# Fused embedding, attention and feed-forward: three changes to the order of work within an image

## The edit

In odd slots the first refill goes ahead of both attended products instead of between them, and `attend_rem` follows them directly, ahead of `gates(4)`, the turning of x and `ups(4)`. In even slots GpSimd does the low parts of the hidden layer 4 and 5 ahead of that of x. In the slot with `m_last`, z is turned behind all three scores and the turning of the embedding, and directly ahead of the first tile of probabilities, with `gates(0)` and `ups(0)` behind these. ScalarE and VectorE are ordered to match.

```diff
+    Z_LATE = {"z0": 1, "z1": 2, "h": 0}
+        def place(self, name):
+            return Z_LATE[name] if self.m_last and name in Z_LATE else USES[self.kind].index(name)
...
 # GpSimd, even slot
                 low(3)
-                if s.ahead:
-                    x_lo(n + 1, s.m_par, 0)
                 low(4)
                 low(5)
+                if s.ahead:
+                    x_lo(n + 1, s.m_par, 0)
 # TensorE, odd slot
                 ups(3)
-                attend(n, 0)
                 fills(0)
-                attend(n, 1)
+                for t in range(T):
+                    attend(n, t)
+                if s.last_j:
+                    attend_rem(n)
                 gates(4)
                 if s.ahead:
                     for f in range(DC):
                         transpose_x(n + 1, ...)
                 ups(4)
-                if s.last_j:
-                    attend_rem(n)
                 gates(5)
 # TensorE, even slot
                 scores(n, 1)
-                if s.ff:
-                    for f in range(DC):
-                        transpose_z(m, s.m_last, s.quad - 1, f, ...)
+                if s.ff and not s.m_last:
+                    turn_z()
                 scores(n, 2)
                 if s.ahead:
                     transpose_embedding(1, DC * k + 2, s.use("h"), s.bank("h"))
+                if s.m_last:
+                    turn_z()
+                    transpose_probs(n, 0, s.use("probs0"), s.bank("probs0"))
                 if s.ff:
                     pe.wait_ge(tp_split, s.use("z1") + 1)
                 gates(0)
                 ups(0)
-                transpose_probs(n, 0, s.use("probs0"), s.bank("probs0"))
+                if not s.m_last:
+                    transpose_probs(n, 0, s.use("probs0"), s.bank("probs0"))
 # ScalarE, odd slot
                 squares(n, 1)
+                if s.last_j:
+                    squares_rem(s.quad)
                 tanhs(4)
...
-                if s.last_j:
-                    squares_rem(s.quad)
                 tanhs(5)
 # ScalarE, even slot
-                if s.ff:
+                if s.ff and not s.m_last:
+                    z_hi()
                 for t in range(T + 1):
                     exponentials(n, t)
+                if s.m_last:
+                    z_hi()
+                    probs_hi(0, s.use("probs0"), s.bank("probs0"))
                 tanhs(0)
 # VectorE, odd slot
                 gates(3)
+                fills(0)
                 add_attended(n, s.par, 0)
                 ups(3)
                 add_attended(n, s.par, 1)
-                fills(0)
+                if s.last_j:
+                    add_attended_rem(s.quad, n)
                 gates(4)
 # VectorE, even slot
                 maxima(n, 1)
-                if s.ff:
+                if s.ff and not s.m_last:
+                    z_lo()
                 maxima(n, 2)
                 if s.ahead:
                     add_positions(s.m_par, s.use("h"), s.bank("h"))
+                if s.m_last:
+                    z_lo()
+                    probs_lo(0, s.his("probs0"), s.bank("probs0"))
                 gates(0)
```

More of the change, by code:

```diff
@@ L122, in __init__ @@
             self.hi_end = k * HI_BODY + HI_START[kind] + len(SPLITS[kind])
+        def place(self, name):
+            return Z_LATE[name] if self.m_last and name in Z_LATE else USES[self.kind].index(name)
         def use(self, name):
-            return self.start + USES[self.kind].index(name)
+            return self.start + self.place(name)
         def bank(self, name):
-            return (USE_START[self.kind] + USES[self.kind].index(name)) % 2
+            return (USE_START[self.kind] + self.place(name)) % 2
         def his(self, name):
@@ L591, in even_slot @@
                 low(3)
+                low(4)
+                low(5)
                 if s.ahead:
                     x_lo(n + 1, s.m_par, 0)
-                low(4)
-                low(5)
                 inverse_std_and_shift(1, n, False, 0)
@@ L908, in fills, with turn_z @@
                         fill(j, k + 1, s.use(f"fill{j}"), s.bank(f"fill{j}"))
+                def turn_z():
+                    for f in range(DC):
+                        transpose_z(m, s.m_last, s.quad - 1, f, s.use(f"z{f}"), s.bank(f"z{f}"))
                 scores(n, 0)
                 scores(n, 1)
-                if s.ff:
-                    for f in range(DC):
-                        transpose_z(m, s.m_last, s.quad - 1, f, s.use(f"z{f}"), s.bank(f"z{f}"))
+                if s.ff and not s.m_last:
+                    turn_z()
                 scores(n, 2)
@@ L1162, in even_slot, with z_hi @@
                     move_pixels(k + 1, 2)
-                if s.ff:
+                def z_hi():
                     for f in range(DC):
                         tokens_hi(zT[0], f, s.ff_cols, s.use(f"z{f}"), s.bank(f"z{f}"))
+                if s.ff and not s.m_last:
+                    z_hi()
                 for t in range(T + 1):
                     exponentials(n, t)
+                if s.m_last:
+                    z_hi()
+                    probs_hi(0, s.use("probs0"), s.bank("probs0"))
                 tanhs(0)
-                probs_hi(0, s.use("probs0"), s.bank("probs0"))
+                if not s.m_last:
+                    probs_hi(0, s.use("probs0"), s.bank("probs0"))
                 tanhs(1)
@@ L1438, in odd_slot @@
                     tokens_lo(xT, 1, tokens, s.his("x1"), s.bank("x1"))
-                if s.last_j:
-                    add_attended_rem(s.quad, n)
                 gates(5)
@@ L1470, in fills, with z_lo @@
                         fill_lo(j, s.his(f"fill{j}"), s.bank(f"fill{j}"))
+                def z_lo():
+                    for f in range(DC):
+                        tokens_lo(zT, f, s.ff_cols, s.his(f"z{f}"), s.bank(f"z{f}"))
                 maxima(n, 0)
                 maxima(n, 1)
-                if s.ff:
-                    for f in range(DC):
-                        tokens_lo(zT, f, s.ff_cols, s.his(f"z{f}"), s.bank(f"z{f}"))
+                if s.ff and not s.m_last:
+                    z_lo()
                 maxima(n, 2)
@@ L1481, in even_slot @@
                     add_positions(s.m_par, s.use("h"), s.bank("h"))
+                if s.m_last:
+                    z_lo()
+                    probs_lo(0, s.his("probs0"), s.bank("probs0"))
                 gates(0)
                 ups(0)
-                probs_lo(0, s.his("probs0"), s.bank("probs0"))
+                if not s.m_last:
+                    probs_lo(0, s.his("probs0"), s.bank("probs0"))
                 gates(1)
```

## The computation

```
h = concat(patches(x) @ W_embed + b_embed + pos_embed, txt)     # 64 images, 196 + 77 = 273 tokens, 256 wide
x = layernorm(h)
q, k, v = x @ Wq.T, x @ Wk.T, x @ Wv.T
y = softmax(q @ k.T) @ v + x
h = h + y / norm(y)
z = layernorm(h)
h = h + (silu(z @ wg.T) * (z @ wu.T)) @ wd.T                    # hidden width 768
```

## Where the time went without the edit

| | us |
|---|---|
| median of 3 runs (lowest, highest) | 1692.32 (1691.85, 1694.55) |
| profiled execution, its own time | 1696.94 |
| its span | 1694.7 |
| TensorE matmul busy | 1596.8 (94%) |
| VectorE busy | 1162.8 (69%) |
| ScalarE busy | 950.9 (56%) |
| GpSimd busy | 799.8 (47%) |

### One profiled run, no edit

The page is one execution under the profiler, slowest core; times in us unless marked ns, Lnnn a source line. Parts: engine busy times, 40 slices in busy tenths (PEclk is TensorE's granted clock), DMA queues, the critical chain, the costliest instruction groups (busy, mean ns, idle before and its releaser), DMA issues.

```text
span 1694.7 us, 41102 instructions
## 1 busy us (share of the span) xinstructions
PE 1596.8 (94%) x12400; PEld 1557.6 (92%) x12400; DVE 1162.8 (69%) x3014; ACT 950.9 (56%) x2685; POOL 799.8 (47%) x1541
## 2 busy tenths in 40 slices
PE   5589999999999999999999999999999999999986
PEld 4589999999999999999999999999999999999986
DVE  3457677766767776676776667777676777667664
ACT  3346565655556665555665555566555656555542
POOL 1135446445445544445554544554454464454453
PEclk9789999999999999999999999999999999999998
DMA  5101211101121110212110121211012111011000
GB/s 161 39 15 40 59 47 47 49 25 48 38 57 46 46 46 15 55 45 55 48 44 28 32 57 46 54 43 43 28 38 57 46 47 49 25 47 40 28 18 15
DMA packets 44158, 74.77 MB, mean 44 GB/s; under 512 B 7060, under 2 KB 41176, under 8 KB 41432
## 3 DMA queue, kind: packets, MB, share of 16 engines
q1 hardware_dynamic: 44120, 74.28, 16.9%
HBM read 47.85 MB, written 17.89 MB: 39 GB/s over the span
## 4 chain that ended last, share of the span: by engine, by line
PE 74%; issue 9%; DVE 7%; POOL 7%; ACT 2%; DMA 1%; POOLq 0%; DVEq 0%; SPq 0%; ACTq 0%
PE attention L609 12%; PE attention L610 11%; PE attention L611 11%; PE feed_forward L748 10%; PE feed_forward L749 9%; PE transposing L614 7%; PE feed_forward L780 5%; PE feed_forward L783 5%; PE transposing L637 3%; PE transposing L617 2%; POOL rstd L471 2%; DVE bn L1284 1%; POOL hid_T_lo L525 1%; POOL one_over_norm L521 1%; DVE feed_forward_parts L1334 1%
## 5 line engine op out<-in xcount | busy, mean ns | idle before, releaser
L525 POOL TENSOR_TENSOR hid_T_lo<-feed_forward_parts,hid_T_hi 128x256 fp32r<-128x256 f32 (+1 forms) x384 | 304.8, 802 | 117.6 <-ACT hid_T_hi L982 116.6
L1326 DVE SCALAR_TENSOR_TENSOR feed_forward_parts<-feed_forward_parts,feed_forward 128x256 f32<-128x256 f32 (+1 forms) x384 | 167.8, 437 | 99.8 <-ACT feed_forward_parts L1052 94.7
L1334 DVE TENSOR_TENSOR feed_forward_parts<-feed_forward_parts,feed_forward 128x256 f32<-128x256 f32 (+1 forms) x384 | 165.2, 430 | 102.4 <-PE feed_forward L749 90.7
L748 PE MATMUL feed_forward<-z_T_hi,w_up_T_hi 128*128 128x256 f32 (+1 forms) x768 | 226.4, 313 | 1.3 <-DVE feed_forward_parts L1326 1.3
L780 PE MATMUL feed_forward<-w_down_T_hi,hid_T_hi 128*128 128x256 f32 (+1 forms) x864 | 215.1, 288 | 12.7 <-POOL hid_T_lo L525 12.7
L748 PE MATMUL feed_forward<-z_T_hi,w_gate_T_hi 128*128 128x256 f32 (+1 forms) x768 | 219.5, 304 | 1.2 <-DVE z_T_lo L1218 1.2
L466 POOL TENSOR_TENSOR minus_mean<-mean_var,minus_one 128x2 f32<-128x2 f32 (+1 forms) x128 | 24.9, 195 | 400.4 <-DVE mean_var L1294 269.0
L982 ACT ACTIVATE hid_T_hi<-feed_forward_parts 128x256 fp32r<-128x256 f32 (+1 forms) x384 | 164.3, 428 | 85.9 <-DVE feed_forward_parts L1334 85.9
L783 PE MATMUL feed_forward<-w_down_T_hi,hid_T_lo 128*128 128x256 f32 (+1 forms) x864 | 210.2, 283 | 0.0
L749 PE MATMUL feed_forward<-z_T_lo,w_gate_T_hi 128*128 128x256 f32 (+1 forms) x768 | 208.5, 290 | 0.0
L749 PE MATMUL feed_forward<-z_T_lo,w_up_T_hi 128*128 128x256 f32 (+1 forms) x768 | 208.2, 289 | 0.0
(11 more groups left out here) (151 smaller groups left out, 4969.0 us busy)
## 6 DMA issues: line engine op xcount, KB each, us to landing
raw_pixels<-in_x SPq DMA_DIRECT2D x32, 1176.0 KB
out_h<-result SPq DMA_DIRECT2D x64, 256.0 KB, 2.2
x_rem_stacked<-x_split_rem_hi SPq DMA_DIRECT2D x128, 32.0 KB, 2.0
h<-in_txt SPq DMA_DIRECT2D x64, 60.0 KB, 1.8
x_rem_stacked<-x_split_rem_lo SPq DMA_DIRECT2D x64, 32.0 KB, 2.4
h_rem_next<-in_txt SPq DMA_DIRECT2D x64, 17.0 KB
result<-x_norm_rem_next SPq DMA_DIRECT2D x16, 68.0 KB
h_rem<-h_rem_next SPq DMA_DIRECT2D x16, 68.0 KB
```

The costliest lines, as they stand in the source:

```text
L525: nc.gpsimd.tensor_tensor(hidT[1][:, c, 0:ff_cols], hid[HID(m_par, c)][:, 0:ff_cols], hidT[0][:, c, 0:ff_cols].bitcast(F32), ALU.subtract) ...
L748: nc.tensor.matmul(dst, weights[0], right[0], start=start, stop=False)
L1326: nc.vector.scalar_tensor_tensor(ga[c % 2][:, 0:ff_cols], th[c % 2][:, 0:ff_cols], 1.0, fb[(2 * c) % 3][:, 0:ff_cols], ALU.add, ALU.mult). ...
L1334: nc.vector.tensor_tensor(hid[HID(m_par, c)][:, 0:ff_cols], ga[c % 2][:, 0:ff_cols], fb[(2 * c + 1) % 3][:, 0:ff_cols], ALU.mult).then_inc ...
```

## Forecast, written ahead of the run

TensorE, busy for 94% of the span, was taken to bound the kernel. Odd images -9 us, fourth images +18 and late z +9 gave +18, taken as +16: 1708 us, range 1693 to 1722.

## On the chip

The kernel now needs 1.4% more time.

The changed kernel takes 1717.89 us (median, 1713.86 to 1719.31) against 1692.51 us: ratio 1.0144, 95% interval 1.0124 to 1.0164. It is 25 us slower.

A forecast was written before the change was run, and what follows sets the result against it.

The forecast's parts named there:

- The refill fills the first wait: Odd images without left-over work: TensorE's 0.28 us before the first attended product goes; about 0.55 us gained, 16 times, 9 us.
- Moving GpSimd's low part of x behind those of the hidden layer gives nothing: Even images: the move gets no gain, as the large hidden waits seen fall at the end of the fourth image's slot.
- The left-over product waits some 2.4 us for the copy: Every fourth image: TensorE idles some 2.4 us until GpSimd's copy ends; the next gate product slips by about 1.6 us.
- About 0.5 us is regained: Every fourth image: the wait for the hidden layer's low parts closes, giving back about 0.5 us of the slip.
- Turning z late: Slot after the fourth image: 1.3 us of idle time in place of 0.75, +0.55 us, 16 times, +9 us.
- The sum, +16 us: Whole kernel: -9 + 18 + 9 = +18 us, taken as +16 because some more slack is likely to be recovered.
- forecast at +1.1 us: Every fourth image: the gate product's slip less the regained hidden wait, +1.1 us, 16 times, +18 us.

## Afterwards

### Why the prediction was right in direction, and which term was too small

**Main cause.** In every fourth image the left-over attended product now stands where its input isn't there yet: GpSimd copies it behind x and two low parts. TensorE waits 2.08 us (31.2 us in 15 waits), and behind 12 of the 15 gaps its granted clock falls from 1.00 to 0.50 for some 3 us. With the copy alone moved ahead of normalising x, and nothing else altered, the kernel took 1664.87 us, 1.8% less than before and not 1.4% more.

The time of a quad of four images, from the start of one left-over product to that of the next, splits the change into its parts. The rows come from the kernel before, from runs of the change with the left-over product and z put back, and with the left-over product alone put back, and from the two kinds of quads of the changed kernel:

| step | a quad, us | difference |
|---|---|---|
| before | 100.1 | |
| refill ahead of the attended products, low parts first | 99.13 | -1.0 |
| and z turned later | 99.56 | +0.43 |
| and the left-over product early, where the clock stayed at 1.00 | 100.48 | +0.92 |
| and the clock fallen to 0.50 | 102.05 | +1.57 |

As an estimate, 16 quads x 0.4 = 6 us for the order and 12 x 1.57 = 19 us for the clock give 25 us. Measured were 25 us between the medians (the interval is 21 to 28 us), and 22.4 us between the two profiled executions.

- **The refill fills the first wait and ends before x is turned, worth 0.55 us in each of the 16 odd images without left-over work.** Right. With only this and the low parts changed, the kernel took 0.9904 of the time before, and a quad 1.0 us less, which is 0.5 us for each of its two odd images if they share alike.
- **Moving GpSimd's low part of x behind those of the hidden layer gives nothing.** It was not tried alone. With the left-over product back in its old place, and the low parts still in the new order, the wait of TensorE for the hidden layer's low parts is 11.7 us against 12.7 before, so it did not close that wait.
- **The left-over product waits some 2.4 us for the copy, and the next gate product slips by 1.6 us.** The wait was right (2.08 us), and so was the slip where the clock stayed at 1.00: from the fourth image's first product of the probabilities with x to the gate product behind the fourth up product it took 8.29 us before and 570.96 - 561.22 = 9.74 us in such a quad, a slip of 1.45 us. This is the failed step all the same: the slip was summed with every matmul behind the gap at full rate. Where the clock fell, the same stretch took 774.96 - 763.77 = 11.19 us, a slip of 2.9 us. Behind the start of the left-over product alone, 3.98 us passed in place of 2.54. With two matmuls of no use put into the gap the clock stayed at 1.00 and the kernel took 1.0026 of the time before in place of 1.0144, though the product came no sooner.
- **About 0.5 us is regained as the wait for the hidden layer's low parts closes.** Right in kind and a little more in size: 12.7 to 2.3 us, 0.65 us a quad. It comes with the early place of the left-over product and its sum: with the product back in its old place the wait is 11.7 us again.
- **Turning z late trades 0.75 us of idle time for 1.3 us, +0.55 us.** Right in sign and somewhat too large: 1.00 us of waits in place of 0.75, and +0.43 us a quad (99.13 to 99.56) between the runs without and with it. The medians of 1679.99 and 1685.54 us in one group of runs give +0.35 us.
- **The sum, +16 us (+1.0 us a quad).** The order alone came out better than forecast, at +0.4 us a quad. Most of that lies in the fourth image, forecast at +1.1 us: the early product's +0.92 less 0.5 us for the refill there is +0.4 us. A slip of 1.45 us and 0.65 us regained give +0.8 us there; where the other 0.4 us came back stays open. The clock, which the sum did not have, added 19 us. That the range of 1693 to 1722 held 1718 us was luck: the two errors worked against each other, and the order as forecast together with the clock would have given 1692 + 16 + 19 = 1727 us.

Open: why the clock stayed at 1.00 behind 3 of the 15 gaps of the same length, and so how long a gap is safe. Not tried are the low parts' order alone, and the early copy in the kernel before.

### What to carry to other kernels

When an instruction is moved ahead, look up the end of each of its inputs, above all small copies on a slow engine that were hidden until then; moving the copy too turned a loss of 1.4% into a gain of 1.8%. Price an idle gap on TensorE twice, by its length and by the matmuls behind it at 0.50 of the clock: here 2.3 us for the first and 1.57 us for the second. When a gain upstream makes an engine reach a fixed wait sooner, the gap grows by that much, and the gain can turn into a fallen clock.

### What the runs showed of the hardware that was not expected

- A gap of 2.08 us in an otherwise busy TensorE was followed by a granted clock of 0.50 in 12 of 15 cases, one of 1.65 us in 1 of 15. The half rate lasted some 3 us and matmuls of 256 columns then started 0.21 us apart in place of 0.12 us.
- Adding 16 matmuls to one slot, 512 instructions in 41614 executed ones, made TensorE wait for issue in 13 further cases, once a quad, for 20.6 us in all (26.2 - 5.6), and instruction traffic rose from 21 to 139 packets. Two larger matmuls in the same place did none of this (21 packets, a single wait of 5.5 us, which the kernel before has too).
